# Rows of B and C in slots of their own, two norms on VectorE, one softplus addition on ScalarE, and fewer multiplications by C on GpSimd

**Trace summary.** How to read it: one execution, slowest core, us unless ns; L and a number is a source line. 1 busy time by engine, 2 the same in 40 slices (tenths; PEclk the granted TensorE clock), 3 DMA queues, 4 the chain that set the end, 5 groups by cost and what they waited for, 6 DMA issues and landing times.

```text
span 465.9 us, 3599 instructions
## 1 busy us (share of the span) xinstructions
PE 293.3 (63%) x1007; PEld 150.0 (32%) x1007; DVE 325.6 (70%) x507; ACT 167.1 (36%) x258; POOL 299.4 (64%) x183
## 2 busy tenths in 40 slices
PE   8579950956594778696657567979363316899100
PEld 3223310422241223232223222647153302688100
DVE  5914999997798988269999999457846683022236
ACT  1427686132332231064343435255450000336004
POOL 4990386199998979739998999242810002778824
PEclk9958985899676777599988899999765555699755
DMA  7128632025254354504526331000162000284473
GB/s 197 58 65 216 273 101 78 13 90 180 90 173 153 125 178 166 193 1 171 190 99 203 146 126 58 1 1 1 46 183 48 0 0 12 56 192 63 35 190 90
DMA packets 32697, 49.64 MB, mean 107 GB/s; under 512 B 5062, under 2 KB 22188, under 8 KB 32684
## 3 DMA queue, kind: packets, MB, share of 16 engines
q1 hardware_dynamic: 29260, 45.24, 30.5%
q0 software_dynamic: 3424, 4.26, 5.1%
HBM read 43.92 MB, written 5.57 MB: 106 GB/s over the span
## 4 chain that ended last, share of the span: by engine, by line
POOL 39%; issue 21%; DVE 13%; DMA 9%; PE 8%; POOLq 4%; ACT 3%; DVEq 1%; SPq 0%
POOL DB L558 15%; POOL DB L535 11%; DMA BC<-bc_rows 5%; POOL ffn_sum_rows L607 4%; DMA ffn_sum_rows<-DB,idx 3%; POOL DB L598 2%; PE PS L1513 2%; POOL BC L505 2%; POOLq L576 2%; PE PS L1364 1%; DVE PS L1008 1%; PE PS L1410 1%; DVE DB L1015 1%; POOL DU L528 1%; POOL rs L501 1%
## 5 line engine op out<-in xcount | busy, mean ns | idle before, releaser
L1425 PE MATMUL PS<-DB,ident 128*128 128x512 f32 x256 | 138.7, 697 | 61.3 <-POOL DB L535 60.8
L558 POOL TENSOR_TENSOR DB<-DU,BC 128x2048 f32<-128x2048 f32 x31 | 139.9, 4515 | 28.1 <-PE PS L1425 13.7
L1425 PEld LDWEIGHTS PS<-DB,ident 128*128 128x128 f32 x256 | 55.1, 223 | 143.9 <-POOL DB L535 79.0
L1008 DVE TENSOR_TENSOR_SCAN PS<-PS,DB 128x1024 f32<-128x1024 f32 x32 | 73.2, 2286 | 19.9 <-POOL DB L558 13.0
L701 ACT ACTIVATE PS<-DT,aneg 128x1024 f32<-128x1024 f32 x32 | 35.8, 1118 | 82.5 <-DVE DB L1010 82.5
L535 POOL TENSOR_TENSOR DB<-DB,BC 128x1024 f32<-128x1024 f32 x24 | 56.8, 2367 | 9.1 <-DVE DB L1015 9.1
L1015 DVE TENSOR_TENSOR_SCAN DB<-PS,DB 128x1024 f32<-128x1024 f32 x24 | 54.7, 2279 | 0.0
L710 ACT ACTIVATE PS<-DT,aneg 128x1024 f32<-128x1024 f32 x32 | 35.8, 1117 | 37.7 <-DVE DB L1015 23.7
L598 POOL DMA_INDIRECT DB<-ffn_in_rows,idx x16 | 15.5, 970 | 48.5 <-DVE idx L1252 43.9
L1010 DVE TENSOR_TENSOR DB<-PS,BC 128x1024 f32<-128x1024 f32 x32 | 39.2, 1225 | 1.1
L607 POOL DMA_INDIRECT ffn_sum_rows<-DB,idx x16 | 25.2, 1573 | 5.5 <-issue 3.7
(11 more groups left out here) (204 smaller groups left out, 474.9 us busy)
## 6 DMA issues: line engine op xcount, KB each, us to landing
BC<-bc_rows SPq DMA_DIRECT2D x32, 1024.0 KB, 5.2
DA<-in_L_ffn_W_dram SPq DMA_DIRECT2D x16, 256.0 KB, 3.7
DB<-ffn_sum_rows SPq DMA_DIRECT2D x8, 256.0 KB, 3.9
ffn_sum_rows<-zero POOLq DMA_DIRECT2D x4, 384.0 KB, 4.9
X<-in_L_attn_x_dram SPq DMA_DIRECT2D x4, 256.0 KB, 3.9
ffn_in_rows<-DB SPq DMA_DIRECT2D x4, 256.0 KB, 2.4
out_dram<-DB SPq DMA_DIRECT2D x4, 256.0 KB, 2.5
XA<-in_L_attn_conv_w_dram SPq DMA_DIRECT2D x1, 512.0 KB, 4.8
```

What stands on the lines that cost most here:

```text
L558: pool.tensor_tensor(DB[:, i, :, :], DU[:, b, :, :], BC[:, i, 0, :].unsqueeze(1).broadcast_to([P, H, T]), ALU.mult).then_inc(s_input_term, 1)
L1008: dve.tensor_tensor_scan(states[0], states[0], DB[:, i, 0, :], 0.0, ALU.mult, ALU.add).then_inc(s_states_first_half, 1)
L1425: last = pe.matmul(PS[:, 2 * hc + h, :], ident[:, :], DB[:, i, h, hc * CH:(hc + 1) * CH], start=False, stop=False, skip_group_check=True)
```

**Starting point.**

| What | Value |
|---|---|
| Median of 3 runs | 466.97 us (466.2 to 467.17) |
| Profiled execution, its own time | 467.6 us |
| Its span | 465.9 us |
| Busy in the span | VectorE 325.6 us (70%), GpSimd 299.4 us (64%), TensorE 293.3 us (63%), ScalarE 167.1 us (36%) |
| Chain that ended last | GpSimd 39%, issue 21%, VectorE 13%, DMA 9%, TensorE 8% |

**Reference program.**

```python
# x: (2, 1024, 128) f32. DI = 256 channels, 16 states, dt rank 64, 8 experts
def mamba(xn, ...):
    x_in, z = split(xn @ in_proj_w.T)
    x_conv  = silu(conv over 4 taps of x_in + conv_b)
    dt_low, B_ssm, C_ssm = split(x_conv @ x_proj_w.T)
    dt = softplus(dt_low @ dt_proj_w.T + dt_proj_b)
    A  = -exp(A_log)
    def step(h, inp):                       # over the 1024 tokens
        dA = exp(dt_t[..., None] * A)
        h  = h * dA + (dt_t * u_t)[..., None] * B_t[:, None, :]
        y  = einsum('bes,bs->be', h, C_t)
    y = ys + x_conv * D
    return (y * silu(z)) @ out_proj_w.T
x = x + mamba(rmsnorm(x), ...);  x = x + square(relu(rmsnorm(x) @ fc.T)) @ proj.T
...
# the outer block: x + layernorm(the part above (layernorm(x)))
# then x + layernorm(mixture of 8 experts, each on its top 256 tokens (layernorm(x)))
```

**Change tried.**

- A slot of `BC` has a DMA and a semaphore for its row of B and others for its row of C. The row of B waits for the input term made from the slot's old one, the row of C for the multiplication by the slot's old one; C of state k - 3 is asked for after B of state k.
- GpSimd multiplies the second half by C in states k with k % 8 in (1, 2, 3, 5, 7), except the last state of each sequence; VectorE does it in the others, which is 13 of the states 2 to 31 instead of 7.
- Chunks 2 and 3 of the first norm are made by VectorE after the convolution, instead of GpSimd. Their turning on TensorE and the copies on ScalarE come later in the order.
- In the softplus of chunks 2 and 3, ScalarE makes 1 + e, and VectorE's subtraction takes the 1 off again.
- ScalarE copies z of the second sequence after the decays of state 17 instead of 16, loads the table of Exp ahead of the first decay's wait, and TensorE has five more warm-up products. The loops over states are unrolled.

```diff
...
-    ON_POOL = (1, 2, 3)
-    NP = len(ON_POOL)
-    ND = RING - NP
+    POOL_STATES = tuple(k for k in range(B * NS) if k % (2 * RING) in (1, 2, 3, 5, 7) and k % NS < NS - 1)
...
-            def load_bc(k):
+            def load_b(k):
                 i = k % RING
-                sp.wait_ge(s_input_term, k + 1)
-                if i in ON_POOL:
-                    sp.wait_ge(s_states_times_c_on_pool, k // RING * NP + on_pool(i + 1))
-                else:
-                    sp.wait_ge(s_states_times_c, k // RING * ND + on_vector(i + 1))
-                sp.dma_start(BC[:, i, :, :], bc_dram[k // NS, :, k % NS, :].unsqueeze(0).broadcast_to([P, 2, T])
-                             ).then_inc(s_bc_slot_loaded[i], 16)
+                if k >= RING:
+                    sp.wait_ge(s_input_term, k - RING + 1)
+                sp.dma_start(BC[:, i, 0, :], bc_dram[k // NS, 0, k % NS, :].unsqueeze(0).broadcast_to([P, T])
+                             ).then_inc(s_b_slot_loaded[i], 16)
+
+            def load_c(k):
+                i = k % RING
+
+                if k >= RING:
+                    if k - RING in POOL_STATES:
+                        sp.wait_ge(s_states_times_c_on_pool, on_pool(k - RING))
+                    else:
+                        sp.wait_ge(s_states_times_c, on_vector(k - RING))
+                sp.dma_start(BC[:, i, 1, :], bc_dram[k // NS, 1, k % NS, :].unsqueeze(0).broadcast_to([P, T])
+                             ).then_inc(s_c_slot_loaded[i], 16)
...
             for k in range(RING):
-                load_bc(k)
+                load_b(k)
+                load_c(k)
             store_bc(2)
             store_bc(3)
-            for k in range(RING, B * NS):
+            for k in range(RING, B * NS + RING - 1):
                 if k == NS:
                     sp.wait_ge(s_bc_stored, 16 * NC)
-                load_bc(k)
+                if k < B * NS:
+                    load_b(k)
+                if k - RING + 1 >= RING:
...
-                if c >= HC:
-                    pool.wait_ge(s_ln1_scales, c + 1)
-                    for j in range(CT):
-                        last = pool.tensor_scalar(xn[:, c, j, :], X[:, c * CT + j, :], mv[:, c, j, 0:1],
-                                                  rs[:, c, j:j + 1], ALU.subtract, ALU.mult)
-                    last.then_inc(s_normed_on_pool, 1)
...
             def second_half_times_c(k):
                 i = k % RING
-                pool.wait_ge(s_states, k + 2)
+                pool.wait_ge(s_states, k + 1)
+                pool.wait_ge(s_c_slot_loaded[i], 16 * (k // RING + 1))
                 pool.tensor_tensor(DB[:, i, 1, :], DB[:, i, 1, :], BC[:, i, 1, :], ALU.mult).then_inc(s_states_times_c_on_pool, 1)
             for k in range(B * NS):
                 b, i = k // NS, k % RING
-                if k >= RING - 1 and (k - RING + 1) % RING in ON_POOL:
+                if k - RING + 1 in POOL_STATES:
                     second_half_times_c(k - RING + 1)
                 if k == 0:
                     pool.wait_ge(s_dt_u_second, 1)
                 if k == RING - 1:
                     pool.wait_ge(s_softplus_exp, NC)
-                if k == 6:
+                if k == RING:
                     dt_u(2)
-                if k == 8:
                     dt_u(3)
                 if k == NS:
                     pool.wait_ge(s_dt_u, 1 + HC)
-                pool.wait_ge(s_bc_slot_loaded[i], 16 * (k // RING + 1))
+                pool.wait_ge(s_b_slot_loaded[i], 16 * (k // RING + 1))
                 if k == 0:
                     pool.wait_ge(s_first_input_half, 1)
                     pool.tensor_tensor(DB[:, i, 1, :], DU[:, b, 1, :], BC[:, i, 0, :], ALU.mult).then_inc(s_input_term, 1)
                     continue
-                pool.wait_ge(s_y_summed, k + 1)
+                if k >= RING:
+                    pool.wait_ge(s_y_summed, k - RING + 1)
                 pool.tensor_tensor(DB[:, i, :, :], DU[:, b, :, :],
                                    BC[:, i, 0, :].unsqueeze(1).broadcast_to([P, H, T]), ALU.mult
                                    ).then_inc(s_input_term, 1)
             for k in range(B * NS - RING + 1, B * NS):
-                if k % RING in ON_POOL:
+                if k in POOL_STATES:
                     second_half_times_c(k)
...
-            def decay_first(b, ring, i):
-                s = ring * RING
-                act.wait_ge(s_states_times_c_first_half, s + (b * NS + i + 1))
-                act.activation(states[0], DT[:, b, 0, :], ACT.Exp, scale=aneg[:, 0, bass.ds(s + i, 1)]
-                               ).then_inc(s_decay_first_half, 1)
-
-            def decay_second(b, ring, i):
-                s = ring * RING
-                if (i - 1) % RING not in ON_POOL:
-                    act.wait_ge(s_states_times_c, ring * ND + (b * (NS // RING) * ND + on_vector(i) + ND))
-                else:
-                    act.wait_ge(s_states, s + (b * NS + i + 1))
-                act.activation(states[1], DT[:, b, 1, :], ACT.Exp, scale=aneg[:, 1, bass.ds(s + i, 1)]
-                               ).then_inc(s_decay_second_half, 1)
+            def decay_first(k):
+                b, s = divmod(k, NS)
+                if k:
+                    act.wait_ge(s_states_times_c_first_half, k)
+                act.activation(states[0], DT[:, b, 0, :], ACT.Exp, scale=aneg[:, 0, s:s + 1]).then_inc(s_decay_first_half, 1)
+
+            def decay_second(k):
+                b, s = divmod(k, NS)
+                if k:
+                    if k - 1 in POOL_STATES:
+                        act.wait_ge(s_states, k)
+                    else:
+                        act.wait_ge(s_states_times_c, on_vector(k - 1))
+                act.activation(states[1], DT[:, b, 1, :], ACT.Exp, scale=aneg[:, 1, s:s + 1]).then_inc(s_decay_second_half, 1)
+
+            def log_argument(c):
+                b, hc = divmod(c, HC)
+                act.wait_ge(s_softplus_exp, c + 1)
+                act.activation(tmp1[b][:, hc, :, :], DU[:, b, :, hc * CH:(hc + 1) * CH], ACT.Identity, bias=1.0
+                               ).then_inc(s_log_argument, 1)
...
             act.wait_ge(s_vector_columns, 1)
-            take_turned_x(2)
             silu_conv(0)
-            take_turned_x(3)
             silu_z(1)
             take_x_dbl(0)
             silu_conv(1)
             absolute(0)
             take_x_dbl(1)
+            take_turned_x(2)
+            take_turned_x(3)
             exponential(0)
             absolute(1)
             exponential(1)
             logarithm(0)
             logarithm(1)
...
             silu_conv(2)
+            act.activation(warm[:, 1:2], zero[:, 0:1], ACT.Exp)
             act.wait_ge(s_a_negated, 1)
             act.wait_ge(s_dt, HC)
-            decay_first(0, 0, 0)
-            decay_second(0, 0, 0)
+            decay_first(0)
+            decay_second(0)
             take_x_dbl(2)
             silu_conv(3)
-            decay_first(0, 0, 1)
+            decay_first(1)
             absolute(2)
             take_x_dbl(3)
-            decay_second(0, 0, 1)
+            decay_second(1)
             absolute(3)
             exponential(2)
             exponential(3)
-            decay_first(0, 0, 2)
-            decay_second(0, 0, 2)
+            decay_first(2)
+            log_argument(2)
+            decay_second(2)
+            log_argument(3)
             logarithm(2)
             logarithm(3)
-            decay_first(0, 0, 3)
-            decay_second(0, 0, 3)
-            with act.Fori(0, NS // RING - 1) as it:
-                for i in range(RING):
-                    decay_first(0, it + 1, i)
-                    decay_second(0, it + 1, i)
+            for k in range(RING - 1, NS):
+                decay_first(k)
+                decay_second(k)
             act.wait_ge(s_dt, NC)
             act.wait_ge(s_ln1_shifts, 1)
-            for k in range(NS):
-                decay_first(1, k // RING, k % RING)
-                decay_second(1, k // RING, k % RING)
-                if k == 0:
+            for k in range(NS, B * NS):
+                decay_first(k)
+                decay_second(k)
+                if k == NS + 1:
                     take_z(2)
                     take_z(3)
-                else:
-                    first_norm(k - 1)
+                elif k > NS + 1:
+                    first_norm(k - NS - 2)
...
+            normed(2)
+            normed(3)
...
                 part = PS[:, bank(c):bank(c) + 2, :]
                 dve.wait_ge(s_logarithm, c + 1)
-                dve.wait_ge(s_softplus_head, c + 1)
-                dve.tensor_tensor(part, part, tmp1[b][:, hc, :, :], ALU.subtract).then_inc(s_tail_difference, 1)
+                if b == 0:
+                    dve.wait_ge(s_softplus_head, c + 1)
+                    dve.tensor_tensor(part, tmp1[b][:, hc, :, :], part, ALU.subtract).then_inc(s_tail_difference, 1)
+                else:
```

(163 more changed lines are left out.)

2 lines of the change are left out of this document (1 added, 1 removed).

**After the run.** The edit saved 6.9% of the run time.

The changed kernel took 434.41 us in the median of 4 runs (431.27 to 437.33), against 466.59 us before (465.76 to 467.17): a ratio of 0.931, with a 95% interval of 0.9222 to 0.9398. The prediction was 437 us with a range of 430 to 447 us. The profiled execution of the changed kernel took 431.74 us, its span is 430.0 us, at a mean granted TensorE clock of 0.825; two of the four runs took 431 to 432 us and two took 437 us, these at 0.810 and 0.795. The traced execution of the kernel before, 467.6 us at 0.794, lies at the long end of that kernel's runs, of which later ones took down to 459.6 us at 0.825, so some of the 35.9 us between the two traces may belong to these executions and not to the change.

A forecast was written before the change was run, and what follows sets the result against it. GpSimd, held by the shared B-and-C DMA, paced most rings; with separate slots VectorE becomes the limit, narrowly. Gains of 18.6 + 1 + 9 + 2.5 + 0.5 = 31.6 us give 435.5 us, taken as 437 us, range 430 to 447 us.

The forecast's parts named there:

- In the states: First scan of state 2 to the last scan's end: 189 us instead of 207.6 us, 18.6 us less.
- GpSimd's ring of four states: GpSimd in the states: four input terms, three multiplications by C and one wait for the B-and-C DMA, 27.8 us.
- the limit at 49.0 us for eight states: VectorE in the states: 49.0 us for two rings plus one more multiplication, narrowly above GpSimd's 47.9 us.
- GpSimd set the pace of most rings: States before the change: GpSimd's 27.8 us ring sets the pace; VectorE alone takes 23.86 us where it does not wait.
- The move of multiplications to VectorE: In the states: VectorE makes six more multiplications of 1.27 us, 7.6 us in all, counted within the 189 us.
- The stop between the sequences: Around VectorE's gates: the wait before them goes and the copy of z no longer holds state 17's decay; within 18.6 us.
- the term of 9 us: Before the states: x_dbl no longer sits behind the turning in TensorE's order, estimated 9 us earlier.
- The table of Exp: Loading the table: saves up to 1 us, counted as 0.5 us in the sum.
- the term of 2.5 us: Softplus: two additions of 5.93 us leave VectorE, ScalarE's logarithms give part back, 2.5 us net.
- 1.5 us of pessimism: Total time: 437 us taken instead of 435.5 us, since two closely matched engines wait for each other at times.
- 1 at their end: At the end: it gets about 1 us nearer.
- The way to a slower kernel: DMA queue in the states: 64 small broadcasts come late, 30 states wait 2.6 us each, 513 us; slower has chance 0.03.

**Why the prediction was right.**

The time was predicted at 437 us, and 434.41 us were measured; 466.59 us before. The change gained in two places, ahead of the 32 states and in them, and the profiled spans (465.9 and 430.0 us) share their difference of 35.9 us as 14.75 and 20.8 us, with 0.35 us behind them. The main cause in the states is that a row of B no longer waits in one DMA with its row of C: with that one DMA put back, the states took 10.6 us longer. The main cause ahead of them is TensorE's order: with the turning (transposition) of two chunks put back ahead of x_dbl, the product that gives dt, B and C, the first scan came 7.4 us later.

**In the states: right in sum.** The prediction had 189 us from the first scan of state 2 to the end of the last scan; the trace has 256.95 + 2.29 - 70.69 = 188.55 us. It said that GpSimd's ring of four states was held up by the one DMA for B and C, and that VectorE would become the limit at 49.0 us for eight states; measured: 49.01 us. With one DMA for both put back alone, the kernel took 443.77 us, its states took 10.6 us longer, and GpSimd waited for that DMA again, eight times for 2.3 to 2.8 us and once for 0.8 us, with one input term of 4.5 us standing between the release of a slot and its next use. One reading of the prediction was too wide: that GpSimd set the pace of most rings. In the kernel before, VectorE waited for input terms for 11.2 us in the first sequence and only for 1.8 us in the second, since GpSimd got ahead while VectorE stood still between the two.

**The move of multiplications to VectorE: worth nothing.** The prediction counted it together with the slots, and didn't see that one of them was enough. With GpSimd multiplying in three states of four again, the kernel took 432.40 us; with one DMA for B and C as well 443.67 us, against 443.77 us with that one DMA alone. With separate slots GpSimd's ring with three multiplications takes 24.81 us, and after the move VectorE's takes 24.5 us: the limit changes its engine and stays where it was. Only the last state of each sequence is another matter, and it comes next.

**The stop between the sequences: right, but not as a price of its own.** Before, VectorE waited 5.83 us for state 15 ahead of its gates, 6.81 us behind them for a decay that stood behind the copy of z, and 5.10 us ahead of the last gates. The prediction said that the wait before the gates goes as VectorE takes state 15, and that the copy of z no longer holds up the decay; both waits went, but for 1.20 us at the copy of z. But with the multiplication of state 15 and the copy of z put back alone, the kernel took 438.08 us and its first gates waited for nothing, though I had expected 11 to 13 us of idle time around them. The wait for state 15 was a GpSimd that ran late, by its DMA waits and by some 2 us for two products dt * x, which the change also moved ahead of the input term of state 4 (104.95 and 118.71 us before); the prediction doesn't name that move, and no run puts it back alone. So the 20.8 us of the states have causes that overlap. Counted first, with the old ends, the separate slots and what came with them give 16.9 us, and the new ends 3.9 us. Counted last, with the new ends in place, the slots give 10.6 us (12.1 us with GpSimd in three states of four), and with one DMA for B and C the new ends and the moved products together give 10.5 us.

**The start: the term of 9 us was mis-sized, in two ways.** The prediction gave 9 us to the turning of norm 3, which no longer stands ahead of x_dbl in TensorE's order. The first scan came 11.48 us earlier. With the turning put ahead of x_dbl again, and the norms on GpSimd, it came 8.25 us later than in the changed kernel, at 53.11 us, and the kernel took 440.94 us. Only 0.8 us of this is where the norms are made: with GpSimd making them in the new order the first scan came at 45.68 us, and the kernel took 432.66 us. So the order gives 7.4 us. The remaining 3.2 us fall where the five warm-up products stand, which the prediction left out; this is read from one trace of each kernel and isn't shown by a run that leaves out the products alone, so an earlier rise of the clock by chance stays a rival. In the changed kernel, where TensorE waits only 0.92 us ahead of them and was granted 1.00 already from 17 to 19 us, their worth isn't measured. After 6.28 us of idle time TensorE was granted 0.50 of its full clock from 26 to 35 us, the lower of its two levels of 1.2 and 2.4 GHz; with warm-up products in front it was granted 0.50 until 29 us and 1.00 from 31 us on. By the Trainium skill, "TensorE: Matmul & The Clock Gate", section "What's actually happening", the lower level is the default and activity releases it; the trace agrees, as the clock rose after TensorE had been at work again, and the same groups took 3.62, 3.78 and 3.61 us without and 2.54, 1.98 and 1.96 us with the products.

**The table of Exp: up to 1 us predicted, nothing found.** The load of 1.28 us before the first decay did leave ScalarE's path, but the kernel with the turning put back has the early load and starts its first scan 3.23 us before the old kernel's; its block of convolution products started 41.15 - 37.93 = 3.22 us earlier already. In the old kernel the decay and the input term of the first scan were ready together, at 56.20 and 56.23 us, so a decay that is ready earlier gained nothing.

**The softplus: the term of 2.5 us measured 3.3 us.** VectorE lost two additions of together 5.93 us and got 3.20 us of waiting for ScalarE's logarithm in their place, less 0.61 us of an older wait: 3.3 us, and the stretch from the first scan to state 2 went from 29.10 to 25.83 us. No run puts the old softplus back, and the gain is not steady: over the seven profiled kernels with the new one the wait is 3.20 to 4.87 us and the stretch 25.8 to 27.5 us. The additions took 2.96 us each in the mean, while GpSimd was at work; the timeline of GpSimd in the kernel before, beside VectorE's pair from 72.26 to 78.19 us, shows with whom:

```profile
70.39 4.50 POOL L558 TENSOR_TENSOR DB<-DU,BC 128x2048 f32<-128x2048 f32 x1 [2.69 <-ACT DU L688]
74.85 2.79 POOL L535 TENSOR_TENSOR DB<-DB,BC 128x1024 f32<-128x1024 f32 x1
```

The same addition took 0.69 us at 45.59 us, with GpSimd idle, and GpSimd's multiplication took 2.79 us here against 2.35 us elsewhere. The Trainium skill, "SBUF — State Buffer", section "SBUF: two separate sides", says that VectorE in some forms and GpSimd take turns at a shared pair of ports, each for a whole instruction. The trace agrees: the pair ends 0.6 us after GpSimd's second instruction, which is one addition of 0.69 us.

**The sum, and 1.5 us of pessimism.** The prediction summed 18.6 us in the states, 1 at their end, 9 at the start, 2.5 for the softplus and 0.5 for the table to 31.6 us; the traces have 19.0, 1.8, 11.5, 3.3 and nothing, with 0.35 us behind the states 35.9 us. The medians differ by 32.2 us only: the traced execution of the kernel before was 1.0 us above its median, and that of the changed kernel, 431.74 us, 2.7 us below its own. So that 434.41 us lies so near to 437 us is partly luck. To the sum, 435.5 us, the prediction added 1.5 us for waits between two engines so closely matched. In 30 states the trace has no wait of VectorE for GpSimd. The way to a slower kernel, broadcasts in one queue that come late, didn't occur: with 64 of them GpSimd had not one wait for a row in the states.

**What to carry to other kernels.**

When a slot of a ring holds two things with different last readers, its reload waits for the later one, and the engine that needs the earlier one pays: look for a DMA wait that comes at the same place in each turn of the ring, and split the slot before moving any work. Moving multiplications off GpSimd was worth nothing here, with one DMA because the DMA wait then came in more places, with two because the other engine's ring was as long; and a stop at a phase boundary can be the debt of an engine that ran late, so it shrinks by itself once that engine keeps up. In an engine's program order, put what another engine's slow step releases behind what is ready already.

**What was not expected of the hardware.**

With five products on constants in front, 1.49 + 0.59 us of TensorE's time, three groups behind a wait of 6.28 us took 6.48 us instead of 11.01 us, and the start was 3.2 us shorter net. Four scalings of 128x128 took GpSimd 5.04 us and, beside a busy VectorE, 7.08 us, where VectorE needed 1.08 to 1.15 us for four.
